# Weaving turned 16-bit halves on GpSimd in place of ScalarE in the six-block FFNs

### What does this kernel compute?

```python
def _block(x, w1, b1, w2, b2):
    h = gelu(einsum('bsd,hd->bsh', x, w1) + b1)       # hidden width 1024
    return einsum('bsh,dh->bsd', h, w2) + b2 + x
for i in range(6):
    x = _block(x, W1[i], B1[i], W2[i], B2[i])
    if i < 5:
        x = layernorm(x, LN_G[i], LN_B[i])
...
x = x + 0.5 * _L0_ffn_ref(_layernorm(x), ...)
x = x + _L0_attn_ref(_layernorm(x), ...)
x = x + 0.5 * _L0_ffn_ref(_layernorm(x), ...)
x = x + 0.5 * _L1_ffn_ref(_layernorm(x), ...)
x = x + _L1_attn_ref(_layernorm(x), ...)
x = x + 0.5 * _L1_ffn_ref(_layernorm(x), ...)
```

### Which lines change?

The weave is issued by GpSimd, at the head of its step and ahead of the two residual operations for `prev`. It waits for the same two semaphores as before. ScalarE no longer has it between the tiles j = 2 and j = 3; its affine at j = 4 waits for the same semaphore `woven`.

```diff
-        def act_weave(act, p, s):
+        def pool_weave(pool, p, s):
             n = turn(p, s)
-            wait_apart(act, (turned, 16 * n + 16), (xT_ready, s))
-            nc.scalar.activation(xTf_halves, halves.rearrange("p (h n) -> p h n", h=2), ACT.Copy)\
+            wait_apart(pool, (turned, 16 * n + 16), (xT_ready, s))
+            nc.gpsimd.tensor_copy(xTf_halves, halves.rearrange("p (h n) -> p h n", h=2))\
                 .then_inc(woven, 1)
...
-                if j == 2 and crossed(older):
-                    act_weave(act, p, older[1])
...
-        def pool_step(pool, p, at, prev):
+        def pool_step(pool, p, at, prev, older):
             g, s, c, blk, par, kind = at
+            if crossed(older):
+                pool_weave(pool, p, older[1])
             if prev is not None:
                 pool_post(pool, owner(p, prev), prev)
...
-                walk(p, pool, lambda at, prev, older: pool_step(pool, p, at, prev))
+                walk(p, pool, lambda at, prev, older: pool_step(pool, p, at, prev, older), 2)
```

### What does the profiler show before the change?

The page is one execution under the profiler, slowest core; times in us unless marked ns, Lnnn a source line. Parts: engine busy times, 40 slices in busy tenths (PEclk is TensorE's granted clock), DMA queues, the critical chain, the costliest instruction groups (busy, mean ns, idle before and its releaser), DMA issues. The chain is left out here.

```text
span 2505.1 us, 48104 instructions
## 1 busy us (share of the span) xinstructions
PE 2440.9 (97%) x15932; PEld 2044.1 (82%) x15932; DVE 1732.7 (69%) x4242; ACT 1545.3 (62%) x2531; POOL 467.8 (19%) x330
## 2 busy tenths in 40 slices
PE   7999999999999999999999999999999999999999
PEld 6865454888888888888888888888878888889888
DVE  6778987676666566777777777777777666566663
ACT  5525667556777777655555555555555677777773
POOL 0042000002323322320101011011001232332230
PEclk9999999999999999999999999999999999999999
DMA  4064340000211211100000000000000120220210
GB/s 169 1 160 78 53 86 3 34 35 17 60 51 26 60 52 24 39 21 1 22 2 21 21 0 21 1 21 21 0 34 1 43 60 17 60 60 19 57 34 26
DMA packets 102841, 94.57 MB, mean 38 GB/s; under 512 B 87056, under 2 KB 92048, under 8 KB 99344
## 3 DMA queue, kind: packets, MB, share of 16 engines
q1 hardware_dynamic: 101648, 92.49, 14.8%
q0 software_dynamic: 1024, 0.13, 0.0%
HBM read 60.89 MB, written 10.49 MB: 28 GB/s over the span
## 5 line engine op out<-in xcount | busy, mean ns | idle before, releaser
L439 PEld LDWEIGHTS ps<-w,hid 128*128 128x128 f32 x5376 | 698.8, 190 | 70.2 <-DVE rb L561 23.2
L439 PE MATMUL ps<-w,hid 128*128 128x256 f32 x5376 | 719.9, 284 | 13.1 <-DVE rb L561 10.9
L382 PE MATMUL ps<-xT,w 128*128 (+1 forms) x2688 | 700.6, 396 | 2.8 <-ACT xT L465 2.8
L650 DVE TENSOR_TENSOR hid<-gel,hid 128x512 fp32r<-128x512 f32 x448 | 355.8, 798 | 430.8 <-ACT hid L515 423.6
L382 PEld LDWEIGHTS ps<-xT,w 128*128 128x128 f32 x2688 | 477.3, 190 | 81.2 <-issue 4.1
L509 ACT ACTIVATE gel<-ps,b 128x512 f32<-128x512 f32 x448 | 304.4, 682 | 341.4 <-issue 325.0
L749 POOL TENSOR_TENSOR xb<-xn,rows 128x1024 f32 (+1 forms) x40 | 166.5, 4162 | 639.9 <-DVE xn L622 639.9
L515 ACT ACTIVATE hid<-gel 128x512 fp32r<-128x512 f32 x448 | 273.0, 622 | 0.0
L1048 PE MATMUL ps<-pT,v_sb 128*128 128x512 f32 (+3 forms) x1152 | 260.8, 357 | 1.9 <-DVE pT L1172 1.9
L1022 PE MATMUL ps<-k_sb,q_sb 128*128 128x512 f32 (+3 forms) x1152 | 252.0, 352 | 0.6 <-DVE q_sb L1190 0.5
L1161 DVE TENSOR_REDUCE negmax<-ps 128x1 f32<-128x128 f32 (+7 forms) x256 | 192.6, 753 | 76.3 <-PE ps L1025 75.1
(11 more groups left out here) (157 smaller groups left out, 2993.2 us busy)
## 6 DMA issues: line engine op xcount, KB each, us to landing
wraw<-in_wffn SPq DMA_DIRECT2D x12, 2048.0 KB, 8.0
wraw<-in_w_a SPq DMA_DIRECT2D x8, 1280.0 KB, 5.5
qk_dram<-rope_hl SPq DMA_DIRECT2D x16, 512.0 KB, 3.6
xT<-qk_dram SPq DMA_DIRECT2D x48, 128.0 KB, 5.4
x<-in_x SPq DMA_DIRECT2D x4, 512.0 KB, 9.8
xb<-in_wffn SPq DMA_DIRECT2D x2, 1024.0 KB, 8.9
rot<-in_rot SPq DMA_DIRECT2D x1, 2048.0 KB, 15.3
xb<-in_wffn SPq DMA_DIRECT2D x1, 2048.0 KB, 15.2
```

The lines of the kernel that those rows point to most:

```text
L382: last = nc.tensor.matmul(ps[:, HPS + j % 4, :], w[par][:, wp, 0, k * HIDDEN + j * PART:k * HIDDEN + (j + 1) * PART], xT[:, xp, k, bass.ds ...
L439: last = nc.tensor.matmul(y_ps[:, t, :], hid[:, hp, j % 4, t * PART:(t + 1) * PART], w[par][:, wp, 1, j * DIM:(j + 1) * DIM], start=j == 0 ...
L650: nc.vector.tensor_tensor(hid[:, 1, j % 4, :], gel[:, j % 4, :], hid[:, 0, j % 4, :].bitcast(f32), ALU.subtract).then_inc(low_done, 1)
```

### What were the times without the change?

| what | value |
|---|---|
| median of 3 runs | 2514.48 us (2505.81 to 2515.28) |
| the profiled execution | 2506.93 us, span 2505.1 us |
| TensorE matmul busy | 2440.9 us, 97% of the span |
| VectorE busy | 1732.7 us, 69% |
| ScalarE busy | 1545.3 us, 62% |
| GpSimd busy | 467.8 us, 19% |
| weaves on ScalarE (L490) | 40, median 2528 ns |
| DMA that turns (L484), to landing | 40, median 4.3 us |

### What did the forecast say?

TensorE was taken to set the pace in the six-block FFNs. Close to no gain from ScalarE and 4 to 10 us of collisions led to 2518 us (2506 to 2538), with 0.75 for within 0.5% and 0.20 for slower.

### What happened to the run time?

Run time went up by 0.54%.

| | before | changed |
|---|---|---|
| median | 2516.39 us (2505.41 to 2531.65, 14 runs) | 2530.46 us (2516.92 to 2537.63, 14 runs) |
| ratio | | 1.0054, 95% interval 1.0034 to 1.0074 |
| profiled execution: time, span, mean granted clock | 2506.93 us, 2505.1 us, 0.997 | 2516.92 us, 2515.1 us, 0.997 |

The changed kernel is about half a per cent slower. The runs of either kernel spread with the clock that was granted (of 31 later runs of the kernel before, one took 2504.41 us at 0.998 and one 2532.78 us at 0.983), so the traces are compared at the equal 0.997, where 10.0 us of span separate them.

What follows compares the result with a forecast made beforehand.

Steps and rivals of the forecast that it cites:

- Nothing to gain from a relieved ScalarE: Six-block FFNs: taking the weave's 2.54 us off ScalarE shortens nothing that TensorE waits for; gain close to nothing.
- The forecast's other side: Output banks: relieved ScalarE also brings them free earlier; all 10.9 us of waiting gone would give 2503 us.
- The length of the copy: GpSimd's weave: 2 to 3 us for 2048 elements, estimated from a cast of 320 elements at 0.449 us.
- The collision: Second `low` of a chunk: a weave ahead of it holds it, the output read and TensorE back; 4 to 10 us.
- its own sum: Collisions over all 40 chunks: a fifth to a quarter of them at 0.5 to 1 us each, 4 to 10 us.
- The number of chunks: Chunks whose residual sums end early, so that the weave holds the second `low`: a fifth to a quarter of 40.
- The size of one collision: Second `low` held by the weave in an affected chunk: 0.5 to 1 us lost each time.
- The 0.7 us: One chunk: sums end at 825.26 us, `low` due at 826.8, weave up to 827.5 or later: 0.7 us or more.
- that the halves land before the sums end: Start of the weave: turned halves land shortly before the residual sums end, so the weave follows right behind the sums.

### Why was the prediction right in its direction, and where it was off?

**Main cause.** The changed kernel is slower because GpSimd's weave starts as soon as its residual sums are over and the turned halves have landed, and in 8 of the 40 chunks that is ahead of VectorE's second `low` (in one of the eight, ahead of the first too). While the weave runs, that `low`, whose two inputs lie in SBUF, stands still; in one such chunk it took 2.64 us in place of 0.69 us. VectorE reads the finished output banks only after it, and TensorE needs those banks. TensorE's wait for the read rose from 10.9 to 20.0 us, 9.1 of the 10.0 us by which the profiled span grew; 13.3 of the 20.0 us fell in the eight chunks. With the weave still on GpSimd but held until the first output bank was read, the wait was 9.9 us and the ratio to the kernel before 1.0009 (0.9991 to 1.0026).

**Nothing to gain from a relieved ScalarE: right.** It was argued that the weave came after the last `high` on which the output read depends, so that its 2.54 us shortened nothing. ScalarE's idle time before the Gelus grew from 325.0 to 429.5 us, about as much as the weaves had taken. The forecast's other side, that the freed ScalarE would also bring the banks free earlier (2503 us; 2514.48 less 10.9 is 2503.6), did not come: with the collision taken away, the time was that of the kernel before.

**The length of the copy: right.** From a cast of 320 elements at 0.449 us, 2 to 3 us were estimated for 2048. The changed kernel's 40 weaves (ns min/median/max, then the first and the last start in us):

```profile
L490 POOL COPY xTf<-lnb x40: 2504/3010/3030, 593.6 to 2442.7; 128x2048 uint16<-128x2048 uint16 x40
```

With nothing in its way the copy takes 2.50 us; the half microsecond more of the median is its own wait for a `low` that was there first.

**The collision: the right mechanism, one term too small.** The forecast was that a `low` that is due behind the start of the weave is held back, and the read and TensorE with it; that a fifth to a quarter of the 40 chunks would lose 0.5 to 1 us each, 4 to 10 us in all. It set the time at 2518 us, 3.5 us over 2514.48 us, the median that it started from. That is below the low end of its own sum, which gives 2518.5 to 2524.5 us. The loss in the trace, 9.1 us, lies at the upper end of the sum, and that between the medians, 14.1 us, beyond it.

The number of chunks was right: eight, a fifth. The trace of the kernel before has nine chunks in which the residual sums end ahead of the second `low`, and in eight of these nine the weave later held a `low`. The size of one collision was the term that was off: TensorE waited 0.54 to 2.28 us in each of the eight, 1.7 us in the mean (13.3 us in all, where it had waited 1.3 us before). The 0.7 us was read from a single chunk in which the sums end 1.5 us ahead of the second `low`, so that the weave would be nearly over when the `low` came. In five of the nine chunks they ended only 0.47 to 0.75 us ahead, which leaves 1.75 to 2.0 us of a copy of 2.50 us. Where the sums end so little ahead, the `low` meets the beginning of the weave and stands for most of it. In three more the sums ended 2.7 to 3.3 us ahead, but in the changed kernel the weave had to wait for the turned halves there, started over 1 us behind the sums, and still met a `low` (0.54, 1.40 and 0.99 us of waiting): that the halves land before the sums end held in 37 chunks and not in these. The most common kind, sums that end only just ahead, is shown by this chunk of the changed kernel, in which TensorE waits 2.20 us:

```profile
638.62 2.40 POOL L750 TENSOR_TENSOR xb<-xb,rows 128x1024 f32 x1 [0.16 <-POOL xb L747]
638.65 5.76 DVE L648 TENSOR_TENSOR hid<-gel,hid 128x512 fp32r<-128x512 f32 x2 [2.47 <-ACT hid L515]
...
640.96 2.96 POOL L490 COPY xTf<-lnb 128x2048 uint16<-128x2048 uint16 x1
...
644.34 1.28 DVE L559 TENSOR_TENSOR rb<-ps,xb 128x512 f32<-128x512 f32 x2
...
645.07 1.69 PE L439 MATMUL ps<-w,hid 128*128 128x256 f32 x12 [2.20 <-DVE rb L559]
```

The 5.76 us are the first two `low`: the sum holds the first, the weave the second, which alone takes 2.92 us. The timeline of the kernel before already showed this chunk: the sum ended at 638.70 + 2.40 = 641.10 us, and the old weave, which follows the second `high` directly, began at 641.44 us. A new weave had to start in between. It is also why the length matters: an unread copy on GpSimd that takes 1.9 us with nothing in its way, with the weave left on ScalarE, brought TensorE's wait for the read to 16.4 us, and the weave in two halves, between which VectorE gets its turn, to 13.8 us, where the whole weave brought 20.0 us.

**A term that the forecast did not have.** Outside the eight chunks in which the weave held a `low`, TensorE's wait for the read fell from 9.6 to 6.7 us. Without this fall the loss would have been 12.0 us. Three of the waits that vanished lay in the chunk right behind one of the eight; why they vanished was not tested.

**Who holds whom.** The Trainium skill, "SBUF — State Buffer", section "Who interferes with whom", says that a VectorE instruction with two inputs in SBUF contends with a GpSimd instruction that reads SBUF, and that issue order decides who blocks. The traces agree both ways: the `low` that came second took 2.64 us, and the weave that came second 3.02 us. They also agree that one SBUF input is no cause of contention: the output read, with its other operand in PSUM, never took over 692 ns in any of the two kernels' 96 instructions, though the weave ran beside it.

**What stays open.** The medians lie 14.1 us apart and the profiled spans 10.0 us. The granted clock differs from run to run in every kernel. A straight line through time against granted clock, for the 31 later runs of the kernel before and for the changed kernel's 14 and 8 runs, puts the changed kernel 11.8 and 12.2 us higher at the equal clock of 0.993; this is an estimate. At 0.997 four runs of the kernel before took 2505.07 to 2505.63 us, and two of the changed kernel 2516.92 and 2517.86 us. By this estimate about 3 us beyond the 9.1 us of waiting for the read are unexplained, by the two traces 0.9 us. The rest of what the medians show is clock: its median was 0.993 in the 31 runs, 0.990 in the 14 and 0.9895 in the 8. Whether the change has a part in that was not tested.

### What carries over to other kernels?

Moving work to an idle engine is free only if that engine excludes no other that stands on the critical path: before giving GpSimd an operation that reads SBUF, look for the two-input VectorE instruction that stands ahead of the critical wait, and ask which of the two starts first. If GpSimd starts first, take the price of each collision from the trace: the length of GpSimd's instruction less the time between its start and the moment at which the other is due (TensorE waited up to 2.3 us here for a copy of 2.5 us). Price all such places, not one. The remedy here was to choose the moment: one more semaphore wait on GpSimd moved the collision to a `low` that had slack, and although VectorE then stood longer in all, TensorE waited no more than in the kernel before.

### What did the runs show of the hardware that was not expected?

More contention cost less time. With the weave held back until the first output bank was read, the 448 `low` took 886 ns in the mean, the most of any kernel here (798 before, 833 changed), and the kernel ran at a ratio of 1.0009.

Every `low` that was held ended at the same distance behind a GpSimd instruction. In the profiles of the six executions (the kernel before, the changed kernel twice, and the three variants) 252 `low` took over 1 us, and each of them ended 0.48 to 0.56 us after the recorded end of a GpSimd instruction, a residual sum, the weave, the unread copy or another.

The prediction did not ask what happens between two GpSimd instructions that follow each other directly; the run with the weave in halves was made for that and bore it out. VectorE gets its turn between them: the `low` that started at 2006.17 us ended at 2007.66 us, while the two copies ran from 2005.36 to 2008.87 us.
